# Scans of a state-space layer, two steps per instruction

### What does this kernel compute?

```python
xc = silu(causal_conv4(x_proj) + conv_b);  dt = softplus(dt_raw);  A = -exp(A_log)
def step(h, (dt_t, B_t, C_t, sg_t, x_t)):              # h: [B, 128 channels, 16 states]
    h = exp(dt_t * A) * h + dt_t * B_t * x_t
    y_t = sum(h * C_t, states)
    s_t = mean(h * sigmoid(sg_t), channels)
y  = group_norm(y + xc * D) * silu(z)
s  = concat([y, s_seq]) @ out_proj.T + res + u
# experts: softmax scores, best 2 of 16 as gates, two shared experts
moe = u + sum_e gate[e] * (u @ Wr[e].T + br[e]) + shared(u)
```

### Which lines change?

The scan and the `hc` product are issued at odd `g` alone, each over the two ring slots of `g - 1` and `g`, which lie side by side (1024 columns). Column 0 of every slot of `da` is set to 0 once and ScalarE writes columns 1 to 511 alone, so the running state is multiplied by 0 where the second step begins. `dbu` gets a ring of 4 instead of 2; the buffers `sx_t` and `sg_t` go, their values standing in `cv0` and `sgs`. Counts of `scan_done` and `hc_rdy` go by pairs. The product of the very last step stays on VectorE.

```diff
-        dbu = sb("dbu", [128, 2, L])
+        dbu = sb("dbu", [128, DRING, L])
...
+        def pairno(b, g):
+            return b * (NG // 2) + (g // 2 + 1)
+        def pair_of(ring, g, size):
+            return ring[:, (g - 1) % size:(g - 1) % size + 2, :]
...
+            dve.memset(da[:, :, 0:1], 0.0)
...
-                if not (isfirst(b) and g < 2):
-                    dve.wait_ge(S["scan_done"], stepno(b, g) - 2)
-                inc(dve.tensor_tensor(dbu[:, g % 2, :], u_ps[g % 2][:, :], b_row[:, slot(b)], ALU.mult), "dbu_rdy")
+                if not (isfirst(b) and g < DRING):
+                    dve.wait_ge(S["scan_done"], pairno(b, g) - DRING // 2)
+                inc(dve.tensor_tensor(dbu[:, g % DRING, :], u_ps[g % 2][:, :], b_row[:, slot(b)], ALU.mult), "dbu_rdy")
...
-                inc(dve.tensor_tensor_scan(hs[:, g % RING, :], da[:, g % DRING, :], dbu[:, g % 2, :], 0.0,
+                inc(dve.tensor_tensor_scan(pair_of(hs, g, RING).rearrange("p j t -> p (j t)"),
+                                           pair_of(da, g, DRING).rearrange("p j t -> p (j t)"),
+                                           pair_of(dbu, g, DRING).rearrange("p j t -> p (j t)"), 0.0,
                                            ALU.mult, ALU.add), "scan_done")
...
-                    scan(b, g)
+                    if g % 2:
+                        scan(b, g)
...
-                go("da_rdy", da[:, g % DRING, :], da_ps[:, :], ACT.Exp, scale=a_neg[:, g:g + 1])
+                go("da_rdy", da[:, g % DRING, 1:L], da_ps[:, 1:L], ACT.Exp, scale=a_neg[:, g:g + 1])
...
-                tt("hc_rdy", hc[:, g % RING, :], hs[:, g % RING, :], c_row[:, slot(b)], ALU.mult)
+                if isinstance(b, int) and (b, g) == (B - 1, NG - 1):
+                    tt("hc_rdy", hc[:, (g - 1) % RING, :], hs[:, (g - 1) % RING, :], c_row[:, slot(b)], ALU.mult)
+                    return
+                tt("hc_rdy", pair_of(hc, g, RING), pair_of(hs, g, RING),
+                   c_row[:, slot(b)].unsqueeze(1).to_broadcast([128, 2, L]), ALU.mult)
...
-                    if g < NG - 1 or after:
+                    if g % 2:
                         outputs(b, g)
```

More of the change, by code:

```diff
@@ L133, in mamba_moe @@
         cv0 = sb("cv0", [128, L]); cv1 = sb("cv1", [128, L])
-        sx_t = sb("sx_t", [128, L]); zl = sb("zl", [128, L]); sz_t = sb("sz_t", [128, L]); sg_t = sb("sg_t", [128, L])
+        zl = sb("zl", [128, L]); sz_t = sb("sz_t", [128, L])
         fv = sb("fv", [128, L]); sf_t = sb("sf_t", [128, L]); gf = sb("gf", [128, L])
@@ L394, in scan @@
                 if not (isfirst(b) and g < RING):
-                    dve.wait_ge(S["hc_rdy"], stepno(b, g) - RING)
+                    dve.wait_ge(S["hc_rdy"], pairno(b, g) - RING // 2)
                     dve.wait_ge(S["sums_done"], b * NQ + g // NQ - 1)
-                inc(dve.tensor_tensor_scan(hs[:, g % RING, :], da[:, g % DRING, :], dbu[:, g % 2, :], 0.0,
+                inc(dve.tensor_tensor_scan(pair_of(hs, g, RING).rearrange("p j t -> p (j t)"),
+                                           pair_of(da, g, DRING).rearrange("p j t -> p (j t)"),
+                                           pair_of(dbu, g, DRING).rearrange("p j t -> p (j t)"), 0.0,
                                            ALU.mult, ALU.add), "scan_done")
@@ L401, in last_output @@
                 b, g = B - 1, NG - 1
-                dve.wait_ge(S["scan_done"], stepno(b, g))
+                dve.wait_ge(S["scan_done"], pairno(b, g))
                 inc(dve.tensor_tensor(hc[:, g % RING, :], hs[:, g % RING, :], c_row[:, slot(b)], ALU.mult),
@@ L591, in _ @@
             dve.wait_ge(S["sx_rdy"], 1)
-            inc(dve.tensor_tensor(xc[:, 0:L], cv1[:, :], sx_t[:, :], ALU.mult), "xc_rdy")
+            inc(dve.tensor_tensor(xc[:, 0:L], cv1[:, :], cv0[:, :], ALU.mult), "xc_rdy")
             exp_sum(0)
@@ L715, in conv_0 @@
                 if not isfirst(n):
-                    act.wait_ge(S["cv_c"], n)
+                    act.wait_ge(S["xc_rdy"], n)
                 go("cv_a", cv0[:, :], xpad[:, bass.ds(n * XP, L)], ACT.Identity, scale=v(V_CW), bias=v(V_CB))
@@ L730, in conv_sigmoid @@
                         act.wait_ge(S["xc_rdy"], n)
-                sigmoid(part, n, ("sx_e", "sx_l", "sx_rdy"), sx_t[:, :], cv1[:, :] if part == 0 else sx_t[:, :])
+                sigmoid(part, n, ("sx_e", "sx_l", "sx_rdy"), cv0[:, :], cv1[:, :] if part == 0 else cv0[:, :])
             def zl_out(n):
@@ L744, in state_sigmoid @@
             def state_sigmoid(part, n):
+                wait_apart(act, (("pe_sg", "sg_e", "sg_l")[part], n + 1))
+                t = sgs[:, slot(n)]
                 if part == 0:
-                    act.wait_ge(S["pe_sg"], n + 1)
-                sigmoid(part, n, ("sg_e", "sg_l", "sgs_rdy"), sg_t[:, :],
-                        bank(n, y_ps)[:, :] if part == 0 else sgs[:, slot(n)])
+                    go("sg_e", t, bank(n, y_ps)[:, :], ACT.Exp, scale=-1.0)
+                elif part == 1:
+                    go("sg_l", t, t, ACT.Ln, bias=one_t[:, :])
+                else:
+                    go("sgs_rdy", t, t, ACT.Exp, scale=-1.0)
             def experts_sigmoid(part, b):
@@ L784, in decay @@
                 if not (isfirst(b) and g < DRING):
-                    act.wait_ge(S["scan_done"], stepno(b, g) - DRING)
-                go("da_rdy", da[:, g % DRING, :], da_ps[:, :], ACT.Exp, scale=a_neg[:, g:g + 1])
+                    act.wait_ge(S["scan_done"], pairno(b, g) - DRING // 2)
+                else:
+                    act.wait_ge(S["set_dve"], 1)
+                go("da_rdy", da[:, g % DRING, 1:L], da_ps[:, 1:L], ACT.Exp, scale=a_neg[:, g:g + 1])
             def gn_apply(b):
@@ L922, in outputs @@
             def outputs(b, g):
-                waits = [("scan_done", stepno(b, g))]
-                if g == 0:
+                waits = [("scan_done", pairno(b, g))]
+                if g == 1:
                     waits.append(("c_row_rdy", 16 * (b + 1)))
@@ L948, in x_silu @@
                 wait_apart(pool, ("sx_rdy", n + 1), ("cv_rdy", n + 1))
-                tt("xc_rdy", xc[:, slot(n)], cv1[:, :], sx_t[:, :], ALU.mult)
+                tt("xc_rdy", xc[:, slot(n)], cv1[:, :], cv0[:, :], ALU.mult)
             def x_dt(n):
@@ L1126, in state_mean @@
             def state_mean(b, q):
-                pe.wait_ge(S["scan_done"], b * NG + NQ * (q + 1))
+                pe.wait_ge(S["scan_done"], b * (NG // 2) + NQ // 2 * (q + 1))
                 if q == 0 and not isfirst(b):
@@ L1137, in state_sum @@
                 if not isinstance(b, int) or (b, q) != (B - 1, NQ - 1):
-                    pe.wait_ge(S["hc_rdy"], b * NG + NQ * (q + 1))
+                    pe.wait_ge(S["hc_rdy"], b * (NG // 2) + NQ // 2 * (q + 1))
                 else:
-                    pe.wait_ge(S["hc_rdy"], B * NG - 1)
+                    pe.wait_ge(S["hc_rdy"], B * NG // 2)
                     pe.wait_ge(S["last_hc_rdy"], 1)
```

### What does the profiler show before the change?

The page is one execution under the profiler, slowest core; times in us unless marked ns, Lnnn a source line. Parts: engine busy times, 40 slices in busy tenths (PEclk is TensorE's granted clock), DMA queues, the critical chain, the costliest instruction groups (busy, mean ns, idle before and its releaser), DMA issues.

```text
span 271.7 us, 3457 instructions
## 1 busy us (share of the span) xinstructions
PE 227.7 (84%) x819; PEld 77.4 (28%) x821; DVE 239.8 (88%) x431; ACT 130.1 (48%) x239; POOL 138.5 (51%) x105
## 2 busy tenths in 40 slices
PE   7899969994799999669859999687969986999581
PEld 2532224420222234213212344122222232222130
DVE  3798735999999999999995999999988899999765
ACT  3885443873433778753322788554223354322040
POOL 1020312499633546876375456875484465356532
PEclk9997557997579999979997999797997999999898
DMA  6926420001741000002641000004621000000101
GB/s 184 377 52 77 138 78 1 0 19 35 93 136 29 0 1 5 19 16 47 94 133 39 0 0 0 19 19 64 119 87 42 0 0 0 0 2 0 40 0 39
DMA packets 11438, 13.62 MB, mean 50 GB/s; under 512 B 752, under 2 KB 9632, under 8 KB 11168
## 3 DMA queue, kind: packets, MB, share of 16 engines
q1 hardware_dynamic: 11424, 13.47, 20.3%
HBM read 7.17 MB, written 4.19 MB: 42 GB/s over the span
## 4 chain that ended last, share of the span: by engine, by line
PE 30%; DVE 28%; issue 16%; DMA 13%; SPq 9%; ACT 3%; DVEq 1%; ACTq 0%
PE f_ps L1111 9%; DMA u_moved<-u 8%; DVE hs L397 7%; SPq L232 7%; DVE dbu L389 4%; DMA u_parts<-u_moved 4%; PE y_ps L1146 3%; PE u_ps L1073 3%; PE g_ps L1105 3%; PE da_ps L1073 2%; PE s_ps L1132 2%; DVE cv L375 2%; DVE xg L410 2%; DVE dt L380 2%; SPq L243 2%
## 5 line engine op out<-in xcount | busy, mean ns | idle before, releaser
L920 POOL TENSOR_TENSOR hc<-hs,c_row 128x512 f32<-128x512 f32 x63 | 83.9, 1332 | 95.9 <-DVE hs L397 57.5
L397 DVE TENSOR_TENSOR_SCAN hs<-da,dbu 128x512 f32<-128x512 f32 x64 | 91.4, 1427 | 0.3 <-PE y_ps L1146 0.3
L642 ACT ACTIVATE da<-da_ps,a_neg 128x512 f32<-128x512 f32 x64 | 43.7, 683 | 80.4 <-PE da_ps L1073 75.5
L1111 PE MATMUL f_ps<-xg,wr 128*128 128x512 f32 x128 | 74.9, 670 | 0.0
L410 DVE TENSOR_TENSOR xg<-g_ps,xn_ch 128x512 f32<-128x512 f32 x64 | 42.9, 671 | 11.0 <-PE g_ps L1105 11.0
L389 DVE TENSOR_TENSOR dbu<-u_ps,b_row 128x512 f32<-128x512 f32 x64 | 43.4, 679 | 6.2 <-PE u_ps L1073 4.7
L1105 PE MATMUL g_ps<-g_parts,sel_ex 48*128 48x512 bf16 (+1 forms) x64 | 26.0, 407 | 22.4 <-DVE xg L410 22.2
L1073 PE MATMUL u_ps<-u_parts,sel_ch 96*128 (+1 forms) x60 | 25.0, 417 | 7.4 <-DMA u_parts<-u_moved 7.3
L1111 PEld LDWEIGHTS f_ps<-xg,wr 128*128 128x128 f32 x128 | 26.2, 212 | 15.2 <-issue 6.6
L1105 PEld LDWEIGHTS g_ps<-g_parts,sel_ex 48*128 48x128 bf16 x64 | 6.0, 93 | 68.2 <-issue 67.8
L1073 PE MATMUL da_ps<-dt_parts,sel_ch 96*128 (+1 forms) x60 | 24.8, 413 | 0.0
(11 more groups left out here) (178 smaller groups left out, 296.8 us busy)
## 6 DMA issues: line engine op xcount, KB each, us to landing
dt_moved<-dt SPq DMA_DIRECT2D x12, 128.0 KB
u_moved<-u SPq DMA_DIRECT2D x12, 128.0 KB
dt_parts<-dt_moved SPq DMA_DIRECT2D x4, 384.0 KB, 6.6
u_parts<-u_moved SPq DMA_DIRECT2D x4, 384.0 KB, 3.3
x_tok<-in_x SPq DMA_DIRECT2D x4, 256.0 KB, 4.5
wr<-in_w_r SPq DMA_DIRECT2D x1, 1024.0 KB, 7.6
x_ch<-in_xT SPq DMA_DIRECT2D x1, 1024.0 KB, 8.6
b_row<-bc_rows SPq DMA_DIRECT2D x4, 256.0 KB, 5.2
```

Source lines behind the costliest of these rows:

```text
L397: inc(dve.tensor_tensor_scan(hs[:, g % RING, :], da[:, g % DRING, :], dbu[:, g % 2, :], 0.0, ALU.mult, ALU.add), "scan_done")
L642: act.activation(dst, src, func, **kw).then_inc(S[name], 1)
L920: pool.tensor_tensor(dst, a, b, op).then_inc(S[name], 1)
L1111: mm = pe.matmul(f_ps[:, :], wr[:, e, :], xg[:, e % 2, :], start=False, stop=(e == E - 1))
```

### How fast was the old version?

| | |
|---|---|
| median of 3 runs | 274.08 us |
| the profiled execution | 271.7 us (span) |
| TensorE busy | 227.7 us, 84% |
| VectorE busy | 239.8 us, 88% |
| ScalarE busy | 130.1 us, 48% |
| GpSimd busy | 138.5 us, 51% |

### What was predicted before the run?

VectorE, busy 88% of the span, was taken to bound the kernel where the change acts. The terms -3 - 3 + 1.5 + 0.8 gave -3.7 us, about -3 after TensorE's share: 271.0 us, between 265.5 and 277.0.

### What happened to the run time?

New time over old: 1.0154, so slower.

The changed kernel takes 278.83 us (median of 4 runs, 276.25 to 279.65) against 274.10 us before (4 runs, 273.32 to 275.27): ratio 1.0154, 95% interval 1.0091 to 1.0216. It is slower by 1.5%.

What follows compares the result with a forecast made beforehand.

Steps and rivals of the forecast that it cites:

- Fixed cost of the scans: On VectorE, 32 scans fewer, each with about 0.1 us of fixed cost: 3 us saved.
- The joined product falls almost wholly beside: GpSimd's product of about 2.45 us runs beside four VectorE products read from PSUM, some 2.4 us, between two joined scans.
- 3 us of waits gained: Half as many scans can meet a GpSimd operation: 3 us counted as gained of 13 us of scan waits.
- the side work: Conv and routing of even steps, said to stand now beside a longer GpSimd product; no separate size given.
- the scan of step 14: At three sequence boundaries it now stands behind the wait for the next u_ps: 1.1 us each, 3.3 us.
- the tail: At the end, hc of steps 14 and 15 both start after the last scan and exclude each other: 0.8 us more.
- the little that TensorE was said to take back: TensorE, 84% busy, takes back some gain where a sum and an expert share a step: -3.7 to about -3 us.
- A net loss of 1.5 us at the boundaries: Between sequences, 3.3 us moved behind the u_ps wait, partly offset by dt_lo and its transfers coming sooner: 1.5 us lost.
- The way to the other side: GpSimd's longer products delay the u split and hit VectorE side work; 2.2 us per boundary, 279 us; slower by over 1%: 0.18.

### Why was the prediction wrong?

The prediction was 271.0 us, faster; the kernel takes 278.83, slower by 1.5%. The main cause is the length of the joined product of C: while GpSimd's product of 2.35 us runs, VectorE operations with two SBUF inputs, its scans among them, wait to its end: a subtraction of 64 columns on the gates (`gres`) took 1.2 us in the mean instead of 0.4. With the same product cut into two of 1.3 us, of the same form and the same waits, the kernel took 272.4 us, 6.4 us less than the changed kernel and a little faster than before (ratio 0.9938, 0.9888 to 0.9989); with one product for each step behind a joined scan it took 272.3 us (ratio 0.991). With the old scans, in every step, and the product joined and so delayed to the odd step, it took 281.1 us, 7.4 us more than before. A second loss, 4.6 us, comes with the rest of the change, and the joined scans gave back 5.9 us.

The medians, all beside the kernel before at 273.7 to 274.2 us, add up so:

| step | kernels compared | us |
|---|---|---|
| scans and products placed in the odd step, with the rings and counts of the change, none joined | 278.3 against 273.7 | +4.6 |
| the two scans joined | 272.3 against 278.3 | -5.9 |
| the two products joined | 278.8 against 272.3 | +6.5 |

They sum to 5.2 where 4.7 was measured; they come from different chips and a few runs each. The interval of a kernel's ratio to the one before reaches 0.5 to 0.9% to either side, so the 4.6, with a ratio of 1.0085 to 1.0257, may be 2.3 to 7.0 us.

- **Fixed cost of the scans, 3 us saved.** Right in kind, too small: joining the scans alone is worth 5.9 us, of which 32 x (2.42 - 2.28) = 4.5 us by the length of free scans (two of 1.21 us against one of 2.28).
- **"The joined product falls almost wholly beside" four products read from PSUM; 3 us of waits gained.** This is the step that failed. Measured over the scans only, it held: their time above that of free ones fell from about 13 us to 80.6 - 32 x 2.28 = 7.6 us. But the four products from PSUM are not all that VectorE does there, and the prediction named the side work and still booked a gain. Against the same kernel with the product cut in two, `gres`, the routing product `pr`, the convs, the copy of the two best scores and the subtraction of the maximum score last 3.2, 2.1, 1.8, 1.6 and 1.6 us longer in sum over the kernel. Others last less, the subtraction for `dm` by 2.1 us and two steps of the gates by 2.0 and 1.4. Together VectorE's side work takes 91.0 us instead of 88.2, and its scans 80.6 instead of 79.7. Against the kernel with single products, VectorE is busy 3.9 us longer (238.1 against 234.2) and waits 3.1 us longer for `g_ps` ahead of `xg`.
- **Placing.** It was not in the sum, except for the scan of step 14, the tail and the little that TensorE was said to take back. The change without any joining cost 4.6 us: both scans and both products in the odd step, with the deeper `dbu` ring, the counts by pairs and the shared buffers that go with them. What of it is the placing itself was not isolated. The even step has no scan under which TensorE could work, and VectorE waits for `g_ps` (14.1 us against 11.0); in the odd step TensorE waits for `xg` through two scans' time (26.3 us against 22.2). VectorE's side work grew by 2.5 us (88.4 against 85.9 us), most of all the two operations of one column on the group mean (`dm`), 4.2 us more in sum. Moving `xg` ahead of the scan made it worse (288.2 us), and taking away TensorE's wait for `dm` gave nothing (278.8 us).
- **A net loss of 1.5 us at the boundaries.** The sign was wrong. By the end of the scan that completes step 13 the changed kernel was 0.5, 2.6 and 3.5 us behind in sequences 0, 1 and 2 (counted from 0), and by the end of the scan that completes step 15 it was 0.2, 1.3 and 2.3 us behind. In sequence 2 the `xg` of step 13 ends 3.5 us later than before (202.66 against 199.19 us), and the first `dbu` of the next sequence starts at 203.96 instead of 203.82, with no idle time ahead of it. TensorE's wait for the transfers fell from 7.3 to 2.0 us over the kernel, and the 2.0 us lie at 38.5 us, in sequence 0, not at a boundary. A wait for a transfer absorbed part of what the steps had lost; what the kernel then still owed was the scan of step 14, and the joined scan, from 204.57, also waited for GpSimd's `o`, which ended at 205.81. The sum had charged the wait at three boundaries, but before the change VectorE idled ahead of the next sequence's first `dbu` at two of them alone (1.40 and 1.26 us).
- **The tail, 0.8 us.** Right: from the end of the last `xg` to the end of the span it is 16.5 us against 15.5, 1.0 us more.
- **The way to the other side, 279 us.** The time was met, and one of its two reasons, the collision of longer products with VectorE's side work. The other, 2.2 us paid at each boundary, did not come about. That the forecast of this way met the measured time is partly luck: it did not have the 4.6 us of the change without joining, nor the 5.9 us that the joined scans gave.

The timeline of the changed kernel at that boundary, steps 14 and 15 of sequence 2:

```profile
202.57 0.68 DVE L397 TENSOR_TENSOR dbu<-u_ps,b_row 128x512 f32<-128x512 f32 x1
...
203.96 0.69 DVE L397 TENSOR_TENSOR dbu<-u_ps,b_row 128x512 f32<-128x512 f32 x1
204.57 3.38 DVE L405 TENSOR_TENSOR_SCAN hs<-da,dbu 128x1024 f32<-128x1024 f32 x1
```

The second `dbu` is the next sequence's first, and no idle time stands ahead of it. Before, that row carried 1.26 us of waiting for `u_ps`. The scan of both steps ends at 207.95 us; before, the scan of step 15 alone ended at 205.68.

### What carries over to other kernels?

Before joining two instructions of an engine that shares a lock with another, list every operation of the other engine that falls into the new, longer one, not the big ones alone: here a 64-column subtraction and an 8-column copy paid more than a microsecond each. Joining pays on the engine that is the bottleneck and whose fixed cost is on the path (the scans, 5.9 us); on the engine that is half idle it saves nothing and lengthens each stretch in which the other waits (6.5 us lost). The two can be had apart: with the scans joined and the products left single the kernel took 272.3 us, though its gain over the kernel before is only 0.9% (0.4 to 1.4%). And in a loop where two engines feed each other through one or two buffers, doing two steps' work in one of them is not to be taken as neutral: the change with nothing joined cost 4.6 us here at the same amount of work, though how much of that is the placing alone stays open.

### What did the runs show of the hardware?

- A VectorE operation of one column, 0.16 us when free, lasted 2.26 us when it started 0.09 us behind a GpSimd product of 2.34 us. A copy of 8 columns with a single input, in SBUF, waited in the same way: in the changed kernel one ran from 189.24 to 190.55 us, 0.02 us past the end of the GpSimd product that had started at 188.18, where it lasted 0.14 us before. In these rows a short operation waits to the end of the product as a long one does.
- A waiting VectorE operation gets in between two GpSimd products issued back to back with no wait between them: `gres` went through in 0.27 us at the seam, and the second product had already been recorded as started (193.60) when it ended (193.72).
- GpSimd waits for a joined scan too: in the changed kernel its operation `o` of 512 columns, 1.28 us long at 204.53, lasted 3.25 us (253.55 to 256.80), over a scan that ended at 255.75.
- A joined GpSimd product of 1024 columns takes 2.35 us, two of 512 take 2 x 1.26 = 2.52: joining saves 0.17 us of GpSimd's time for each pair, on an engine that is busy half of the span.
